# Later loads of the second feed-forward matrix, and ternary signs split between VectorE and GpSimd

**Profile.** One profiled execution on the slowest core, in us unless ns is written; L12 is line 12 of the kernel. 1 busy time (PEld: TensorE's weight loads), 2 busy tenths in 40 slices (PEclk: granted clock), 3 DMA queues, 4 the chain that ended last, 5 costly groups with the idle time before them and its releaser, 6 DMA issues. The chain is left out here.

```text
span 1480.3 us, 25341 instructions
## 1 busy us (share of the span) xinstructions
PE 1155.3 (78%) x7838; PEld 672.1 (45%) x7839; DVE 855.6 (58%) x3205; ACT 459.9 (31%) x813; POOL 742.3 (50%) x936
## 2 busy tenths in 40 slices
PE   3384898898898898798898887850698899999980
PEld 2041653653653653653653633520454555555540
DVE  6468775765765765765765755254344444555542
ACT  3332134234234134234234234220232333333330
POOL 2200375765764764764763764865133444444440
PEclk9577899999899999999899989975799999999995
DMA  9614436736737737737737624645999999777769
GB/s 346 154 35 50 154 131 143 294 107 134 302 119 149 276 116 148 280 106 147 272 100 152 252 90 149 218 141 201 395 358 356 242 253 211 136 133 134 137 98 342
DMA packets 137634, 279.85 MB, mean 189 GB/s; under 512 B 15165, under 2 KB 50693, under 8 KB 137162
## 3 DMA queue, kind: packets, MB, share of 16 engines
q1 hardware_dynamic: 74170, 120.97, 27.9%
q10 hardware_dynamic: 44304, 115.09, 22.9%
q0 software_dynamic: 19072, 42.68, 14.6%
HBM read 174.75 MB, written 117.32 MB: 197 GB/s over the span
## 5 line engine op out<-in xcount | busy, mean ns | idle before, releaser
L1724 PE MATMUL bank<-ring,xT 128*128 x1140 | 218.1, 328 | 18.2 <-issue 13.5
L1186 DVE CUSTOM_DVE_ANT_0 probs<-bank,mask_q 128x256 f16<-128x256 f32 x512 | 190.0, 419 | 45.8 <-issue 44.3
L531 POOL TENSOR_TENSOR chunks<-chunks 128x512 f16<-128x512 f32 (+1 forms) x192 | 187.5, 1004 | 5.2
L880 PE MATMUL bank<-k_stack,q_stack 65*128 65x256 f16 x512 | 113.2, 308 | 70.2 <-DVE row_max L1186 39.5
L1645 POOL DMA_INDIRECT acc_dram<-y,index x95 | 147.6, 1554 | 30.0 <-issue 21.2
L1724 PEld LDWEIGHTS bank<-ring,xT 128*128 128x128 f16 x1140 | 107.5, 97 | 101.8 <-issue 59.6
L658 ACT ACTIVATE probs<-bank 128x1024 f32<-128x1024 f32 x128 | 127.6, 1024 | 78.4 <-PE bank L902 78.1
L1644 POOL TENSOR_TENSOR last_nothing<-ones 1x1 f16<-1x1 f16 x95 | 18.4, 194 | 215.6 <-ACT y L1676 115.8
L1755 PE MATMUL bank<-ring,hT 128*128 x475 | 118.0, 379 | 0.5 <-DVE hT L1888 0.5
L899 PE MATMUL bank<-mask_k,ident 128*128 128x512 f16 x256 | 98.6, 385 | 17.9 <-DMA q_stack<-m_dram 12.1
L504 POOL TENSOR_TENSOR rstd<-var_eps,neg_half 128x1 f32<-128x1 f32 x48 | 26.6, 554 | 164.4 <-DVE var_eps L1218 164.4
(11 more groups left out here) (247 smaller groups left out, 2169.8 us busy)
## 6 DMA issues: line engine op xcount, KB each, us to landing
w_dram<-chunks ACTq DMA_DIRECT2D x66, 640.0 KB, 3.6
ring<-w_dram SPq DMA_DIRECT2D x32, 1280.0 KB, 10.7
x_rows<-xs_dram ACTq DMA_DIRECT2D x95, 264.0 KB, 4.4
chunks<-gu ACTq DMA_DIRECT2D x64, 384.0 KB, 5.1
xs_dram<-zeros_dram SPq DMA_DIRECT2D x8, 1056.0 KB, 16.0
q_stack<-q_dram SPq DMA_DIRECT2D x32, 256.0 KB, 8.1
chunks<-da ACTq DMA_DIRECT2D x32, 256.0 KB, 5.6
chunks<-db ACTq DMA_DIRECT2D x64, 128.0 KB
```

What stands on the lines that cost most here:

```text
L531: ins = pool.tensor_tensor(dst, src, high, ALU.subtract)
L880: last = pe.matmul(bank[:, 6 + u % 2, r * SEQ:(r + 1) * SEQ], q_stack[0:ROWS_A, h, qt * P:(qt + 1) * P], k_stack[0:ROWS_A, g, :], start=Tr ...
L1186: last = dve.tensor_tensor_reduce(out=biased_scores[:, 2 * (u % 2) + r], in0=bank[:, 6 + u % 2, r * SEQ:(r + 1) * SEQ], in1=mask_q[:, qt, ...
L1724: last = pe.matmul(bank[:, 2 + u % 2, 0:GU], xT[:, u % XBUFS, lp, ft, :], columns(slot, ft // 2, rp, ft % 2 * GU, GU), start=(ft == 0 and ...
```

**Timings so far.**

| what | value |
|---|---|
| time, median of 3 runs | 1478.17 us (1473.52 to 1478.86) |
| the profiled execution | 1482.02 us, span 1480.3 us, granted clock 0.907 |
| busy shares over the span | TensorE 78%, VectorE 58%, GpSimd 50%, ScalarE 31% |
| DMA in the first of 40 slices (37 us each) | 346 GB/s, DMA engines at 9 tenths |
| VectorE's compare-and-subtract, 128x1365 (L1450) | 1.64 us each |
| VectorE's signs (L1443 to L1450) | from 99.72 to 133.60 us |
| GpSimd cast of 128x512 (L527) | mean 531 ns |
| last copy of the attention of batch 0 (ScalarE L667) | at 124.60 us, 1.01 us long |

**Computes.**

```python
def ternary_quant(w):
    s = jnp.mean(jnp.abs(w))
    q = jnp.clip(jnp.round(w / s), -1.0, 1.0) * s
    return w + jax.lax.stop_gradient(q - w)
# _L0_ffn_ref
h1 = jnp.einsum('bsd,hd->bsh', x, ternary_quant(w1))
h3 = jnp.einsum('bsd,hd->bsh', x, ternary_quant(w3))
g = jax.nn.silu(h1) * h3
return jnp.einsum('bsh,dh->bsd', g, ternary_quant(w2))
# the whole: x is (8, 256, 512), the hidden width is 1365
x = x + _L0_xattn_ref(_layernorm(x, axis=-1), ctx_2048, ...)   # 32 heads, 8 groups, masked softmax
x = x + _L0_ffn_ref(_layernorm(x, axis=-1), w1, w3, w2)
x = x + _L1_xattn_ref(_layernorm(x, axis=-1), ctx_2048, ctx_2048)
x = x + _L1_ffn_ref(_layernorm(x, axis=-1), ...)               # 32 experts, top 4
```

**Patch.** SyncE loads `w2`, the output weights and the router weights after it has issued the first `stack_keys_queries`, not before the stores of the preamble. The signs take two compares on VectorE, one into `below`, now two buffers, and one into the destination; GpSimd then subtracts one from the other. The second buffer of `below` lies in `xres`. So SyncE, in `step(-1)`, waits for all twelve pieces ahead of the load of `xres`, which is the first thing that this step issues.

```diff
@@ dense_layers
-    below = chunks[:, 3 * HIDDEN:].bitcast(F16)[:, 0:HT * P]
+    below = [chunks[:, 3 * HIDDEN:].bitcast(F16)[:, 0:HT * P],
+             xres[:].rearrange("p t d -> p (t d)").bitcast(F16)[:, 0:HT * P]]
@@ sync, step(b)
             if c_too:
+                if not back:
+                    sp.wait_ge(s["compared"], 3 * FT)
+                    sp.wait_ge(s["ternary_made"], 3 * FT)
                 sp.dma_start(xres[:], pick(x_d, c).rearrange("(t p) d -> p t d", p=P)).then_inc(s["xres_loaded"], 16)
             ...
             if not back:
-                sp.wait_ge(s["ternary_made"], 3)
+                sp.wait_ge(s["ternary_made"], 3 * FT)
                 load_context_rows(c)
@@ sync, preamble
             sp.dma_start(w3_parts[ft], w3_d[:, ft]).then_inc(ternary_loaded[1], 16)
-        sp.wait_ge(s["w2_zeroed"], 1)
-        sp.dma_start(w2_raw[:, 0:HT - 1, :], ...)
-        sp.dma_start(w2_raw[0:TAIL, HT - 1, :], ...)
-        for i in (3, 4):
-            sp.dma_start(raw[i], split[i][0]).then_inc(s["last_loaded"], 16)
         sp.wait_ge(s["counts_zeroed"], 1)
 ...
         stack_keys_queries(0)
+        sp.wait_ge(s["w2_zeroed"], 1)
+        sp.dma_start(w2_raw[:, 0:HT - 1, :], ...)
+        sp.dma_start(w2_raw[0:TAIL, HT - 1, :], ...)
+        for i in (3, 4):
+            sp.dma_start(raw[i], split[i][0]).then_inc(s["last_loaded"], 16)
@@ gpsimd, step(b)
-            elif c_too:
+            else:
+                for i, (_, dsts) in enumerate(ternary):
+                    for j in range(FT):
+                        pool.wait_ge(s["compared"], i * FT + j + 1)
+                        pool.tensor_tensor(dsts[j], dsts[j], below[j % 2][:, 0:dsts[j].shape[1]],
+                                           ALU.subtract).then_inc(s["ternary_made"], 1)
                 add_bias(b + 1)
@@ vector, ternary_signs
                 for j in range(FT):
-                    n = dsts[j].shape[1]
-                    chained(dve.tensor_scalar(below[:, 0:n], parts_[j], thresholds[:, i, 1:2], None, ALU.is_lt))
-                    ins = dve.scalar_tensor_tensor(out=dsts[j], in0=parts_[j], scalar=thresholds[:, i, 0:1],
-                                                   in1=below[:, 0:n], op0=ALU.is_gt, op1=ALU.subtract)
-                    if j < FT - 1:
-                        chained(ins)
-                ins.then_inc(s["ternary_made"], 1)
-                dve.wait_ge(s["ternary_made"], i + 1)
+                    n, piece = dsts[j].shape[1], i * FT + j
+                    if piece >= 2:
+                        dve.wait_ge(s["ternary_made"], piece - 1)
+                    dve.tensor_scalar(below[j % 2][:, 0:n], parts_[j], thresholds[:, i, 1:2], None, ALU.is_lt)
+                    dve.tensor_scalar(dsts[j], parts_[j], thresholds[:, i, 0:1], None,
+                                      ALU.is_gt).then_inc(s["compared"], 1)
...
+            dve.wait_ge(s["ternary_made"], 3 * FT)
             dve.memset(w_out[:], 0.0).then_inc(s["chunk_lo"], 2)
```

More of the change, by code:

```diff
@@ L177, in dense_layers @@
              "first_loaded last_loaded small_loaded w2_zeroed w_hi w_lo low_step consts_made iotas counts_zeroed "
-             "zeros_stored pad_made pad_stored magnitudes_made totals_made ternary_made pre_step").split()
+             "zeros_stored pad_made pad_stored magnitudes_made totals_made compared ternary_made pre_step").split()
     s = {n: sem(n) for n in names}
@@ L467, in _ @@
             sp.dma_start(w3_parts[ft], w3_d[:, ft]).then_inc(ternary_loaded[1], 16)
-        sp.wait_ge(s["w2_zeroed"], 1)
-        sp.dma_start(w2_raw[:, 0:HT - 1, :],
-                     w2_d[0:(HT - 1) * P].rearrange("(t p) d -> p t d", p=P)).then_inc(ternary_loaded[2], 16)
-        sp.dma_start(w2_raw[0:TAIL, HT - 1, :], w2_d[(HT - 1) * P:HIDDEN]).then_inc(ternary_loaded[2], 16)
-        for i in (3, 4):
-            sp.dma_start(raw[i], split[i][0]).then_inc(s["last_loaded"], 16)
         sp.wait_ge(s["counts_zeroed"], 1)
@@ L486, in _ @@
         stack_keys_queries(0)
+        sp.wait_ge(s["w2_zeroed"], 1)
+        sp.dma_start(w2_raw[:, 0:HT - 1, :],
+                     w2_d[0:(HT - 1) * P].rearrange("(t p) d -> p t d", p=P)).then_inc(ternary_loaded[2], 16)
+        sp.dma_start(w2_raw[0:TAIL, HT - 1, :], w2_d[(HT - 1) * P:HIDDEN]).then_inc(ternary_loaded[2], 16)
+        for i in (3, 4):
+            sp.dma_start(raw[i], split[i][0]).then_inc(s["last_loaded"], 16)
         sp.wait_ge(s["zeros_stored"], 16 * (FT + 1))
@@ L664, in keep_raw @@
             if c == 0:
-                act.wait_ge(s["ternary_made"], 1)
+                act.wait_ge(s["ternary_made"], FT)
             act.copy(attn_raw[:, gg].rearrange("p r n -> p (r n)"),
@@ L974, in step @@
             if b == 0:
-                pe.wait_ge(s["ternary_made"], 3)
+                pe.wait_ge(s["ternary_made"], 3 * FT)
             if back:
```

**Effect.** The kernel now needs 2.5% more time.

The changed kernel takes 1512.28 us (median of 4 runs, 1511.27 to 1515.3); the kernel before, timed beside it, takes 1475.85 us (1473.3 to 1478.86). The ratio is 1.0249, with a 95% interval of 1.0228 to 1.027: 36.4 us slower.

The account below looks back on a forecast made before the run. DMA engines bound the preamble, GpSimd paces the signs. Loads give 10 us, but signs end near 126, scores start near 136 and reciprocals come near 165, 23 us later, not won back: 1502 us, 8 in 10 for 1489 to 1522.

Parts of the forecast that it names:

- The direction and its mechanism: First attention step: the maxima's store waits behind all twelve sign pieces, reciprocals 23 us later; slower by over 0.5%: chance 0.92.
- the length of the signs: First attention step: GpSimd paces twelve pieces at 2.7 us, 33 us plus 3 us start and hand-over, ending near 126.
- this tail: Signs: compares and subtractions slowing each other on shared access to SBUF would add up to 20 us.
- The gain of the later loads: Preamble: moving 3.9 MB of loads behind the query stack starts the first scores 10 us earlier, near 49 us.
- The tail behind the wait: After the last sign: 10 us for store and stacking, scores near 136 lasting 27 us, turn 1.5, reciprocals near 165.

**Why the prediction was right, and which terms were off.**

**The direction and its mechanism were right.** The forecast was 1502 us, 23 to 24 us above the 1478.2 us from which it reckoned, because the wait for the signs stands in SyncE's queue ahead of the store of the row maxima. The kernel took 1512.28 us, 36.4 us more than before. **The main cause is this wait:** with the waits and the load of `xres` moved behind the store and stacking of the maxima and the step's other transfers, and nothing else changed, the kernel took 1484.5 us, so the order of the queue costs 27.7 us. It turns two pieces of work that ran side by side, the 34 us of signs on VectorE and the scores, exponentials and value products on TensorE and ScalarE (98.71 to 125.6 us before), into one behind the other: TensorE stands for 66.3 us until the transfer of the maxima lands.

**The term that was mis-sized is the length of the signs.** The forecast had GpSimd pace at 2.7 us per piece, 36 us in all, ending near 126 us. They took 50.8 us (91.19 to 142.02), 4.2 us per piece. A subtraction that nothing held up did take 2.77 us, near what was forecast; what failed is the assumption that VectorE's compares would run under it. A fast compare started under a subtraction took 3.20 us instead of 0.93 and ended 0.73 us behind it. The prediction named this only as a tail, "would add up to 20 us"; it added 15, and belonged in the likeliest case. That 1512 us still fell inside the range of 1489 to 1522 us rests on the room left for this tail, and on some luck: the reciprocals came 18 us later than forecast, the time only 10, as the kernel before turned out 2.3 us quicker than its first median and about 5 us of the delay did not reach the end. Two runs show it. With the signs back on VectorE alone, and the wait still in front, the kernel took 1495.9 us, 16.4 us less. With the compares as operations of two tensors that read their threshold from PSUM, slower alone (1.57 us) but undisturbed by GpSimd, a piece took 2.97 us within a matrix, the signs took 41.5 us and ended near 130.6 us, and the kernel took 1501.6 us. That this is the forecast figure is partly luck: its signs still ended 4.6 us and its reciprocals 6 us later than forecast (171.1 us against 165).

**The gain of the later loads was right in size.** Forecast were 10 us. Moved alone, the loads brought the first scores from 59.10 to 50.01 us and the kernel to 1466.3 us, 9.1 us below its time before. The bandwidth of the moved loads was the reason given, and it is not the whole: with them gone, the store of the queries of batch 0 is issued at 34.08 us, as soon as VectorE has made them (34.06), where SyncE came to it at 38.75 us though they were ready at 33.66. From the issue of the query stack to the first scores it then takes 13.3 us (38.13 to 51.41), against 11.9 before (47.17 to 59.10). How much of the gain is bandwidth and how much the queue was not separated.

**The tail behind the wait came out near.** The forecast gave the transfers 10 us from the last sign to the scores; it was 12.6 us (142.02 to 154.57): the store of the maxima lands 5.6 us after its issue, with four transfers of 0.5 MB issued just ahead of it, where before the stacking followed it after 2.1 us. From those scores to the reciprocals the forecast had 28.5 us, and it was 28.5 (154.57 to 183.06). The reciprocals come 41.2 us later than before, where 23 were forecast; 39.5 of them are left when the next step starts (195.79 against 156.31), and 36.4 in the times.

The loss can be taken apart by single changes. From the kernel before, at 1475.4 us beside these runs: later loads −9.1 us (1466.3); the wait in front of the maxima, signs on VectorE, +29.6 (1495.9); the split of the signs +16.4 (1512.3). In the other order the split comes first, +18.2 (1484.5), and then the wait, +27.7. Each chain ends at the changed kernel by its making; what it tells is that the two orders agree within 2 us. The slowest and the fastest run of one changed kernel lie 4 to 10 us apart, so a term is good to a few us. The shift of the start of `step(0)`, the next step, in each kernel's trace is near the shift of its time:

| kernel | start of `step(0)` against before | time against before |
|---|---|---|
| later loads alone | −9.9 us | −9.1 us |
| maxima ahead of the wait | +11.1 us | +9.1 us |
| signs on VectorE, wait in front | +20.2 us | +20.5 us |
| compares from PSUM | +27.5 us | +26.2 us |
| the whole change | +39.5 us | +36.4 us |

Most of the loss is thus made before this step starts. The agreement within about 3 us sets one trace against medians. The traces by themselves are coarser: behind the start of `step(0)` the profiled execution took 1324.0 us in the kernel before and 1314.0 in the changed one, with 1311.6 to 1320.4 in the others, and that of the kernel before was a long one, 1482.0 us against a median of 1475.9. So it is not shown whether the later steps win back a few us.

**What to carry to other kernels.**

A wait in an in-order DMA queue holds up everything issued behind it. When a buffer is borrowed, here `xres` as scratch, put the wait for its release, and its next load, behind every transfer that does not need it; here the place of its two waits and one load is worth 27.7 us. Before work is split between VectorE and GpSimd, look in a trace for a fast VectorE operation that started under a GpSimd one: if it ends with it, the two add up instead of overlapping, and a slower form with its second operand in PSUM can be the quicker one (1512.3 to 1501.6 us here). First compare the engines alone: here VectorE made a whole piece of the signs in 2.64 us, and GpSimd's subtraction took 2.53 to 2.77 us by itself, so that even the split that overlaps took 41.5 us for all signs where VectorE alone took 33.9. The quickest kernel measured here has the later loads and no split, 1466.3 us.

**What was not expected of the hardware.**

- Two fast compares and one GpSimd subtraction of 128x1365 take 3.96 to 4.19 us together, little less than their sum of 0.93 + 0.93 + 2.77 = 4.6 us; two compares of 1.57 us with the threshold in PSUM and the same subtraction take 2.97 us.
- Not only large and fast operations wait: VectorE's product of one element per partition into `ffn_scale`, which takes 0.16 us in the kernel before, took 2.77 us when it started 0.08 us behind a subtraction (139.26 and 139.18 us), and as long in the kernel with the threshold in PSUM. It delayed nothing here, as the signs end with that subtraction.
- The exclusion works both ways: a subtraction started under a fast compare took 3.38 us instead of 2.77.
- Two 16-bit inputs are hardly quicker for GpSimd than a 32-bit and a 16-bit one: 1365 elements took 2.53 us with one scratch buffer and 2.77 with the other, 1.85 and 2.03 ns each, and 4.05 us for 2048 is 1.98 ns.
